# Split fp32r products for part of a shared first layer, and a routing exponential placed behind the shared activations

**Profile.** The page is one execution under the profiler, slowest core; times in us unless marked ns, Lnnn a source line. Parts: engine busy times, 40 slices in busy tenths (PEclk is TensorE's granted clock), DMA queues, the critical chain, the costliest instruction groups (busy, mean ns, idle before and its releaser), DMA issues.

```text
span 162.9 us, 3553 instructions
## 1 busy us (share of the span) xinstructions
PE 144.3 (89%) x1082; PEld 120.5 (74%) x1082; DVE 117.4 (72%) x400; ACT 99.3 (61%) x326; POOL 113.3 (70%) x132
## 2 busy tenths in 40 slices
PE   6955989899799995499999999999999999999950
PEld 2323758668267763286988999999999999999850
DVE  1999999989775188986598666656666666798333
ACT  3488977462864310334766777776777777988401
POOL 5598999642877777777777677777576767685600
PEclk9999999999999999569999999999999999999997
DMA  3879960400011111721322225242211194055324
GB/s 114 238 221 402 417 268 4 116 0 0 16 53 49 58 58 49 164 70 49 98 66 85 67 84 148 71 128 69 80 50 48 32 331 126 34 166 167 110 83 129
DMA packets 19717, 18.40 MB, mean 113 GB/s; under 512 B 2818, under 2 KB 17410, under 8 KB 19698
## 3 DMA queue, kind: packets, MB, share of 16 engines
q1 hardware_dynamic: 17426, 13.48, 26.9%
q0 software_dynamic: 2272, 4.69, 8.3%
HBM read 11.43 MB, written 6.73 MB: 111 GB/s over the span
## 4 chain that ended last, share of the span: by engine, by line
PE 66%; DVE 15%; ACT 5%; DMA 5%; POOL 4%; issue 3%; SPq 0%; ACTq 0%; POOLq 0%; DVEq 0%
PE bank L1200 19%; PE bank L1211 19%; PE bank L1065 6%; PE bank L1082 6%; PE bank L1000 4%; PE bank L1021 3%; PE bank L1185 3%; DVE wring L904 2%; DMA tt<-y_rows 2%; DMA xs<-in_x 2%; PE bank L1012 2%; PE bank L981 2%; DMA y_rows<-zs,dest_u 1%; DVE bn L594 1%; ACT xr L499 1%
## 5 line engine op out<-in xcount | busy, mean ns | idle before, releaser
L432 POOL DMA_INDIRECT y_rows<-zs,dest_u x39 | 51.2, 1314 | 19.9 <-DVE zs L917 18.7
L555 ACT ACTIVATE he<-bank,wring 128x128 f32<-128x128 f32 x156 | 44.6, 371 | 6.9 <-PE bank L1200 6.9
L1200 PE MATMUL bank<-xgt,wring 128*128 128x128 f32 x312 | 41.7, 277 | 0.2
L1211 PE MATMUL bank<-wring,he 128*128 128x128 f32 x312 | 41.3, 275 | 0.4 <-DVE zs L917 0.4
L426 POOL DMA_INDIRECT sorted_rows<-xr,pos_u x32 | 32.1, 1004 | 9.5 <-issue 9.5
L1200 PEld LDWEIGHTS bank<-xgt,wring 128*128 128x128 f32 x312 | 37.9, 192 | 1.1 <-DVE wring L904 0.9
L1211 PEld LDWEIGHTS bank<-wring,he 128*128 128x128 f32 x312 | 38.0, 192 | 0.6 <-DVE zs L917 0.6
L904 DVE COPY wring<-exw_s 128x1156 f32 x39 | 29.9, 768 | 6.4 <-DVE zs L917 2.5
L917 DVE TENSOR_TENSOR zs<-bank,wring 128x128 f32<-128x128 f32 x39 | 11.3, 291 | 17.1 <-PE bank L1211 17.1
L1065 PE MATMUL bank<-xn2t,shw_s 128*128 128x512 f32 x32 | 18.2, 657 | 4.3 <-ACT hs L469 4.3
L1082 PEld LDWEIGHTS bank<-shw_s,hs 128*128 128x128 f32 x128 | 17.0, 201 | 5.3 <-issue 4.8
(11 more groups left out here) (186 smaller groups left out, 194.2 us busy)
## 6 DMA issues: line engine op xcount, KB each, us to landing
exw_s<-in_exw SPq DMA_DIRECT2D x1, 4112.0 KB, 16.3
xg<-sorted_rows SPq DMA_DIRECT2D x39, 65.0 KB, 2.3
tt<-y_rows SPq DMA_DIRECT2D x3, 512.0 KB, 4.4
xs<-in_x SPq DMA_DIRECT2D x4, 256.0 KB, 3.9
out_x<-xs SPq DMA_DIRECT2D x3, 256.0 KB, 2.3
y_rows<-zs,dest_u POOLq DMA_INDIRECT x39, 2.2
sorted_rows<-pad_rows SPq DMA_DIRECT2D x8, 65.0 KB
shw_s<-in_shw SPq DMA_DIRECT2D x1, 514.0 KB, 5.0
```

What stands on the lines that cost most here:

```text
L432: pool.indirect_dma_start(y_dram, bass.IndirectOffsetOnAxis(dest_u[:, u:u + 1], 0), ys[:, b, :], None).then_inc(scattered[b], 16)
L555: act.activation(he[:, b, c, :], HU[b][c // 2][:, c % 2 * P:c % 2 * P + P], ACT.Silu, bias=wring[:, b, OB1 + c:OB1 + c + 1]).then_inc(h_ma ...
L1200: ins = pe.matmul(HU[b][c // 2][:, c % 2 * P:c % 2 * P + P], wring[:, b, c * P:c * P + P], xgt[:, b, :], start=True, stop=True)
L1211: ins = pe.matmul(YB[:, 0:C], he[:, b, c, :], wring[:, b, OW2 + c * C:OW2 + c * C + C], start=(c == 0), stop=(c == IC - 1))
```

**Starting point.**

| | before |
|---|---|
| median time | 164.66 us |
| time of the profiled execution | 164.66 us |
| its span | 162.9 us |
| PE busy | 144.3 us (89%) |
| DVE busy | 117.4 us (72%) |
| ACT busy | 99.3 us (61%) |
| POOL busy | 113.3 us (70%) |
| chain that ended last | PE 66%, DVE 15%, ACT 5%, DMA 5%, POOL 4% |

**Task.**

```python
def _L0_ffn_ref(x, Wr1, br1, Wr2, br2, Ws1, bs1, Ws2, bs2, We1, be1, We2, be2):
    # x: 2 x 1024 tokens of 128 channels; I = 512, E = 8 experts, K = 2
    xf = x.reshape(-1, Cc)
    logits = jax.nn.relu(xf @ Wr1 + br1) @ Wr2 + br2
    gates = jax.nn.softmax(logits, axis=-1)
    tg, ti = jax.lax.top_k(gates, K)
    tg = jax.nn.softmax(tg / K, axis=-1)
    out = jax.nn.silu(xf @ Ws1 + bs1) @ Ws2 + bs2          # the shared part
    for e in range(E):                                      # the experts
        h = jax.nn.silu(xf @ We1[e] + be1[e]) @ We2[e] + be2[e]
        w = jnp.sum(tg * (ti == e), axis=-1)
        out = out + w[:, None] * h
    return out.reshape(Bb, Tt, Cc)

x = x + _L0_attn_ref(_layernorm(x, axis=-1), ...)   # a diagonal recurrence
x = x + _L0_ffn_ref(_layernorm(x, axis=-1), ...)
```

**Modification.** For the last two of the four groups, the shared first layer is done in `float32r`: weights and tokens are each split into a rounded part and the rest, and three products (high by high, high by low, low by high) are added up. ScalarE makes the rounded parts, the vector engine the rests. The gate Tanh goes behind all shared activations, the second Tanh into the units, and the vector engine's work for the gate weights and for the third table is dealt out over the first units. The bias addition and two weight copies go ahead of the fourth choice.

```diff
+CHOICE_AT = 8
+SPLIT = 2
+PLAIN = GROUPS - SPLIT
...
+        w1_parts = [sb(f"w1_part{n}", [P, I], F32R) for n in range(2)]
+        x_parts = [sb(f"x_part{n}", [P, SPLIT, GT], F32R) for n in range(2)]
...
+            def high_rows(g):
+                act.wait_ge(t2_done, g + 1)
+                act.copy(x_parts[0][:, g - PLAIN, :], YB[:]).then_inc(high_made, 1)
+
...
             take_t2(2)
             shared_silu(3)
+            high_rows(2)
             normalize2(3)
             take_router(2)
             take_t2(3)
             shared_silu(4)
             take_router(3)
-            for n in range(5, 10):
+            high_rows(3)
+            act.wait_ge(ld_sh, 32)
+            act.copy(w1_parts[0][:], shw_s[:, 0:I]).then_inc(w_high, 1)
+            for n in range(5, IC * GROUPS):
                 shared_silu(n)
             act.wait_ge(shifted, 1)
             act.activation(rising[:], gates[:], ACT.Tanh, scale=0.5).then_inc(halved, 1)
-            for n in range(10, 12):
-                shared_silu(n)
-            act.wait_ge(wdiff, 1)
-            act.activation(wtmp[:, 1, :], wtmp[:, 0, :], ACT.Tanh, scale=0.25).then_inc(tanhed, 1)
-            for n in range(12, IC * GROUPS):
-                shared_silu(n)
+
+            def choice_tanh():
+                act.wait_ge(wdiff, 1)
+                act.activation(wtmp[:, 1, :], wtmp[:, 0, :], ACT.Tanh, scale=0.25).then_inc(tanhed, 1)
+
...
                 unit(u, u)
                 if u + 2 < UNITS:
                     take_x(u + 2)
+                if u == CHOICE_AT + 4:
+                    choice_tanh()
...
             offsets(first_regs, SEG_AT[0], SEGMENTS[0][1])
-            choose(2)
-            put(2)
-            tally(1)
-            choose(3)
-            put(3)
-            tally(2)
-            table(1)
-
...
+            def low_weights():
+                v.wait_ge(w_high, 1)
+                v.tensor_tensor(w1_parts[1][:], shw_s[:, 0:I], w1_parts[0][:].bitcast(F32), ALU.subtract).then_inc(low_made, 1)
+
+            def low_rows(g):
+                v.wait_ge(high_made, g - PLAIN + 1)
+                v.tensor_tensor(x_parts[1][:, g - PLAIN, :], xn2t[:, toks(g)], x_parts[0][:, g - PLAIN, :].bitcast(F32),
+                                ALU.subtract).then_inc(low_made, 1)
+
-            weights_of_gates()
+            choose(2)
+            low_weights()
+            low_rows(2)
             v.wait_ge(ld_ex, 32)
             ex = exw_s[:].rearrange("p (e w) -> p e w", e=E)
             link(v.tensor_tensor(ex[:, :, OB2:], ex[:, :, OB2:], bs2_s[:, None, :].broadcast_to([P, E, C]), ALU.add))
             set_weights(offs[0], 0)
             set_weights(offs[1], 1)
-            weights_of_choice()
+            put(2)
+            tally(1)
+            choose(3)
+            weights_of_gates()
+            low_rows(3)
+            put(3)
+            tally(2)
+            table(1)
             add_shared(0)
             offsets(next_regs, SEG_AT[1], SEGMENTS[1][1])
-            list_classes(2)
-            list_rows(2)
-            mark_past(2)
             add_shared(1)
-            v.wait_ge(tanhed, 1)
-            v.tensor_scalar(wk[:, 0, :], wtmp[:, 1, :], -0.5, 0.5, ALU.mult, ALU.add)
-            v.tensor_scalar(wk[:, 1, :], wtmp[:, 1, :], 0.5, 0.5, ALU.mult, ALU.add).then_inc(wk_made, 1)
             add_shared(2)
             take_x(0)
             for u in range(UNITS):
...
                 if u == 1:
+                    list_classes(2)
+                elif u == 2:
+                    list_rows(2)
+                elif u == 3:
+                    mark_past(2)
+                elif u == 4:
                     step_experts(2)
-                elif u == 2:
+                elif u == 5:
                     sum_experts(2)
-                elif u == 3:
+                elif u == 6:
                     step_rows(2)
-                elif u == 4:
+                elif u == 7:
                     sum_rows(2)
+                elif u == CHOICE_AT:
+                    inverse_of_falling()
+                elif u == CHOICE_AT + 1:
+                    gates_of_halves()
+                elif u == CHOICE_AT + 2:
+                    choice_difference()
+                elif u == CHOICE_AT + 6:
+                    weights_of_choice()
...
-                ins = pe.matmul(HB[n % 2][:], shw_s[:, c * P:c * P + P], xn2t[:, toks(g)], start=True, stop=True)
+                if g < PLAIN:
+                    ins = pe.matmul(HB[n % 2][:], shw_s[:, c * P:c * P + P], xn2t[:, toks(g)], start=True, stop=True)
+                else:
+                    pe.wait_ge(w_high, 1)
+                    pe.wait_ge(high_made, g - PLAIN + 1)
+                    pe.wait_ge(low_made, g - PLAIN + 2)
+                    for m, (w, x) in enumerate(((0, 0), (0, 1), (1, 0))):
+                        ins = pe.matmul(HB[n % 2][:], w1_parts[w][:, c * P:c * P + P], x_parts[x][:, g - PLAIN, :],
+                                        start=(m == 0), stop=(m == 2))
                 ins.then_inc(sh1, 1)
```

More of the change, by code:

```diff
@@ L19 @@
 BF16 = mybir.dt.bfloat16
+F32R = mybir.dt.float32r
 I32 = mybir.dt.int32
@@ L227, in seq_moe_kernel @@
         shifted, halved, wdiff, tanhed, shift2_made = (sem(n) for n in ("shifted", "halved", "wdiff", "tanhed", "shift2_made"))
+        high_made, low_made, w_high = sem("high_made"), sem("low_made"), sem("w_high")
         sh1, sh_act, sh2, sh_added = (sem(n) for n in ("sh1", "sh_act", "sh2", "sh_added"))
@@ L874, in weights_of_gates, with inverse_of_falling @@
                 v.tensor_tensor(gates[:], ranked[:], top, ALU.subtract).then_inc(shifted, 1)
-            def weights_of_choice():
+            def inverse_of_falling():
                 v.wait_ge(halved, 1)
@@ L880, in weights_of_choice, with gates_of_halves, choice_difference @@
                 link(v.reciprocal(gates[:], gates[:]))
+            def gates_of_halves():
                 link(v.scalar_tensor_tensor(gates[:], rising[:], 1.0, gates[:], ALU.add, ALU.mult))
                 link(v.tensor_reduce(gsum[:], gates[:], AX.X, ALU.add))
+            def choice_difference():
                 link(v.reciprocal(ginv[:], gsum[:]))
@@ L885, in weights_of_choice @@
                 v.tensor_tensor(wtmp[:, 0, :], wtmp[:, 0, :], ginv[:], ALU.mult).then_inc(wdiff, 1)
+            def weights_of_choice():
+                v.wait_ge(tanhed, 1)
+                v.tensor_scalar(wk[:, 0, :], wtmp[:, 1, :], -0.5, 0.5, ALU.mult, ALU.add)
+                v.tensor_scalar(wk[:, 1, :], wtmp[:, 1, :], 0.5, 0.5, ALU.mult, ALU.add).then_inc(wk_made, 1)
             def weigh(k, i, signal):
@@ L991, in second_turn @@
                     pe.wait_ge(xn2t_made, g)
+                if g > PLAIN:
+                    pe.wait_ge(high_made, g - PLAIN)
                 transposes(YB, xr, g, xn2_made, t2_done)
```

**Effect.** Faster: a run takes 3.7% less time than it did.

The changed kernel takes 158.71 us (median of four runs, 158.54 to 159.13) against 164.87 us before: the ratio is 0.9633, with a 95% interval of 0.9595 to 0.9671. The forecast was 158.9 us. Ratios leave disturbed runs out, so one can differ a little from the ratio of two medians.

The account below looks back on a forecast made before the run. TensorE was taken as bound by a wait for ScalarE's late exponential, not by its work. Units starting about 6.5 us sooner, less 0.8 us inside them, gave 5.7 us saved, hence 158.9 us, range 156.8 to 162.0.

Parts of the forecast that it names:

- Wait and slow clock: Shared activations: TensorE's 4.29 us idle behind ScalarE's exponential and about 2.4 us at the low clock should go, saving 6.7 us.
- Three fp32r passes: Eight shared first-layer products: three fp32r passes take 0.64 us instead of 0.86 us, saving 1.7 us in all.
- TensorE waits 1.5 us for the fourth choice: Last ranking: TensorE arrives about 1.5 us early, since the fourth choice stands behind split, weight copies and bias addition.
- The copy ahead of the last normalization: Before the last normalization: a 0.6 us copy was charged at 0.5 us.
- Steps on the vector engine inside the units: Units: 0.88 us table steps and the moved reciprocal precede the weight copy; partly hidden, they cost 0.8 us more.
- Scatters on GpSimd begin at 84.31 us as before: Units: row spreading is not shortened; scatters start with some five results queued and catch up at about 1.5 us each.
- feared slow case: Units and split products: queue never empties, result loads come late, passes take 0.43 us; about 165.5 us. Slower was given 0.06.

**Why the prediction was right in its sum, and where its steps missed.**

The main cause: before, ScalarE took the shared activations in order and stood in the middle of them for 8.29 us, waiting for the input of an exponential (the gate Tanh), so TensorE idled 4.29 us and then ran the next pieces at a low clock (0.67 granted from 62.5 to 73 us, gap included). With the two Tanh moved and the table and gate steps dealt out over the units, but all products left in plain fp32, the kernel took 159.00 us; with the whole change 158.71 us; before 164.84 to 164.87 us. With the gate Tanh put back between the activations, but its input still made ahead of the second table, so that it began at 60.78 us instead of 66.48, the kernel took 158.71 us as well. So the gain comes from the shared activations no longer standing behind a late exponential, and the split adds nothing that can be measured.

- **Wait and slow clock, forecast at 4.3 + 2.4 = 6.7 us: right.** With the two Tanh moved and the products left plain, the granted clock from 62.5 to 73 us rose from 0.67 to 1.00, and the stretch from the sums behind the last ranking to the first unit's turn fell from 16.48 us (60.25 to 76.73) to 9.72 us (60.46 to 70.18): 6.76 us. That is the idle 4.29 us and the 2.47 us by which the pieces behind it were longer at the low clock (2.07, 1.71 and 1.30 us against 0.86, 0.89 and 0.86).
- **Three fp32r passes at 0.64 us instead of 0.86, forecast to win 1.7 us over eight products: too large.** In the chain of waits of the runs with the split three passes take 0.69 us. The five products behind the last ranking win 0.82 us, 0.16 us each, so eight win about 1.3 us on TensorE. And this gain pays only for its own preparation. With the split taken out of the change the kernel took 158.75 us, the same; with the split alone it took 166.31 us, a ratio of 1.0047 (0.9994 to 1.0100). The copies and subtractions bring the last ranking 0.86 us later, and the products win 0.82 us behind it.
- **TensorE waits 1.5 us for the fourth choice: too large.** It waited 0.41 us, and 0.16 us for a subtraction that the forecast had left out. The copy ahead of the last normalization cost 0.45 us, as forecast (0.5). The two errors, too much gain and too much wait, partly cancelled, and that was luck: the forecast's terms, 6.7 + 1.7 - 0.5 - 1.5, make 6.4 us, which it rounded to 6.5. Measured they are 6.76 + 1.3 - 0.45 - 0.16 - 0.41 = 7.04 us, and the first unit turned 7.03 us sooner. The second, held 0.63 us by its gather, turned 6.84 us sooner.
- **Steps on the vector engine inside the units, 0.8 us more: right in the total, not in its parts.** From the second unit's turn to the end of the last unit's product it is 75.41 us (70.61 to 146.02) against 74.63 us before (77.45 to 152.08): 0.78 us. The dealt table steps cost no more than before: to the tenth unit's turn it is 15.39 us against 15.44 before. From there to the fourteenth's, where the moved reciprocal (0.95 us) and the other gate steps stand, it is 8.68 us against 7.58, and 8.68 to 8.69 in three further kernels with the same steps. The last units then won 0.27 us back, for which the forecast had no term. In two of the three further kernels they lost another 0.3 to 0.4 us instead, and the totals there were 1.4 and 1.5 us, so the sum of 0.78 us is luck in part.
- **Scatters on GpSimd begin at 84.31 us as before: wrong, without cost.** They began at 86.58 us. The 32 spreads of rows ahead of them took 34.5 us against 32.1, and the two longest, beside the units' weight copies, 1.72 and 1.80 us instead of 0.96. From there to 118.20 us 22 scatters followed each other every 1.44 us (31.62 / 22), below the 1.9 us of a unit, and the one behind them waited 0.93 us for its data: the queue had emptied. The feared slow case of 165.5 us, a queue that never empties and passes of 0.43 us, did not come. Of its 6.6 us above the forecast only the passes had a price, 1.7 + 3.4 = 5.1 us; the late result loads had none.

**What to carry to other kernels.**

An engine that works in order passes a late input on to everything behind it: look for the one instruction whose wait has a releaser far from its neighbours, and either move it behind the work that others need or make its input earlier; one of the two was enough here for the gate Tanh, with the second Tanh in the units both times. Price such a wait with what follows it, since 4.29 us of idle TensorE cost 2.47 us more at the low clock. A faster form of a product is worth its saving less the path of its preparation: here 0.82 us won against 0.86 us lost.

**What the runs showed of the hardware.**

Three fp32r products of 128x128 by 128x512 took 0.69 us in the chain, 0.23 us each, against 0.86 us for one such product in fp32, which the trace shows as two instructions.

A spread of rows that GpSimd issues took 0.96 us by itself, but 1.72 us (78.32 to 80.04) when the vector engine's weight copy ran from 79.16 to 79.92, and 1.80 us (80.34 to 82.14) beside the copy from 81.27 to 82.03: it ended 0.1 us behind the copy in both. The Trainium skill, "SBUF — State Buffer", section "Who interferes with whom", says that such a copy can hold a port that the two engines share, so that the other blocks; the trace agrees in that both spreads ended only behind the copy. The section also gives the port to whichever instruction was issued first, and there the trace does not agree: both spreads began 0.8 to 0.9 us before the copies. Larger operations of the vector engine with two inputs ran beside both as well (78.15 to 79.03 and 80.25 to 81.13), so that the copy alone did it is not shown.

In the kernel before, TensorE idled 4.29 us up to 67.42 us, and its granted clock was 0.50, the lower level, from 67.4 to 71 us and 1.00, the upper, from 73 to 77 us. With the gap gone, with the two Tanh moved and plain products, it was 1.00 from 62.5 to 73 us. The Trainium skill, "TensorE: Matmul & The Clock Gate", section "What's actually happening", names the two levels, 1.2 and 2.4 GHz; the pieces of 1.71 us against 0.89 us agree with nearly a factor of two.
